# Ranking the nodes' segments during the sort's tail and the attention

## The chip, the cores and the metric

The kernel runs on one core of one Trainium2 chip. What is compared is the device time in microseconds (us) of one launch. The engines are TensorE (PE in the profile; PEld is its weight load), VectorE (DVE), ScalarE (ACT), GpSimd (POOL) and SyncE (SP), which here only issues DMAs. Each engine works through its own list of instructions in order; the lists meet in semaphores.

## What is computed

An input x of 128 samples x 128 tokens x 64 joints x 3 goes through a tokenizer (three convolutions with layer norms), an attention block and a graph-routed mixture of experts:

```python
h = _L0_tok_ref(x, ...)                            # 16384 tokens of 64
h = h + _L0_attn_ref(_layernorm(h, axis=-1), ...)
h = h + _L0_ffn_ref(_layernorm(h, axis=-1), ..., L0_ffn_edge_index)
```

The last term is a graph attention over 16384 nodes and 262144 random edges (edge_index, 2 x 262144 of int32), and its four scores per node choose two of four experts:

```python
h = (x_flat @ W_gat).reshape(M, HEADS, NUM_EXPERTS)
a_src = (h * att_src).sum(-1)
a_dst = (h * att_dst).sum(-1)
e = jax.nn.leaky_relu(a_src[src] + a_dst[dst], negative_slope=0.2)
e_max = jax.ops.segment_max(e, dst, num_segments=M)
ee = jnp.exp(e - e_max[dst])
denom = jax.ops.segment_sum(ee, dst, num_segments=M)
msg = h[src] * (ee / (denom[dst] + 1e-16))[:, :, None]
agg = jax.ops.segment_sum(msg, dst, num_segments=M)
...
topk_s, topk_i = jax.lax.top_k(scores, TOP_K)
out = out + g[..., None] * (hh @ W2[ei] + b2[ei])  # for each expert ei
```

## The kernel before

Four stages run one after the other, each with its own buffers and its own instruction lists: `tokenizer_and_sort`, `attention`, `graph`, `mix_experts`. The stages are barriers: the next one starts when every engine has finished the last one, DMAs included.

**Tokenizer and sort.** 16 groups of 8 samples (GB = 8) pass through the convolutions, a few pipeline steps apart; each convolution's input is split on DVE into a rounded part and a rest by `split_layer` (a cast, L172, and a subtraction, L174), which waits for POOL's gain and shift (L463). Beside it DVE sorts the edges. An edge is one 32-bit key, the destination in its upper 14 bits and the source in its lower 14, held as 128 rows of 2048 keys. The bitonic passes (`stage`, L206: two or four min/max operations) are DVE's too; after each pass `between()` counts, and with every fourth pass it calls the next split. So the split of the last layer and group is called in the middle of the last passes, and the passes after it stand behind it in DVE's list. Exchanges between partitions are DMAs of SP.

**Attention.** A pipeline of 18 steps over 16 groups of 8 x 128 tokens: step s works on group s in its first phase (A: norm, projections of q and kv), on group s-1 in its second (B) and on group s-2 in its third (C: MLP, new h, the norm called z, the graph's per-node table). PE and SP run the middle steps in hardware loops (Fori), and so do ACT, POOL and DVE (`run`). POOL has 13 operations in a step, in this order: the adds h + x and + bias (L899, L901), the power and product of the second norm (L904, L906, which make n2, the MLP's input), qexp (L911), powers and product of the first norm (L915 to L920), qsoft (L924), nA (L928), the norm z (L932, L934), one add (L937). Each waits for DVE's statistics (L985 and others). The table that the graph stage reads, 20 numbers per node, goes to DRAM (`node_src`) and, split in two planes of high and low bits, stays in SBUF; the four destination scores go to DRAM (`node_dst`).

**Graph, the rank stage.** Ahead of its loop the stage finds for each of the 16384 nodes where its segment of sorted edges ends. For 512 nodes at a time DVE compares a ramp with each row's last destination (`rows_not_above`, L1614); PE multiplies that with the step between neighbouring columns (`row_step`, 2048 wide, L1355), so that a column of the product holds the keys' destinations of the row in which the node's segment ends; DVE (L1627) and ACT (L1439) count the ones not above the node, half of the columns each. This is 128 tiles of 128 nodes with four matmuls of 512 columns each. From the counts come `end_i` (last edge), `count` (number of edges; zero is masked) and `start_i` (first edge). The stage also makes the transposed rows of sources (`src_rows`, by 16 transposes), the flags of equal neighbours (`keep`, L1564), and 4 MB of zeros in DRAM (`dst_at_start`), into which POOL scatters the nodes' scores at their segments' starts, 128 indirect DMAs (L1305). The shift of each row's neighbours to the partition beside it is a DMA over 127 partitions (L1276 among them).

**Graph, the loop.** The edges are worked through in 32 chunks of 64 columns (CW = 64, CHUNKS = 32). For each column the 20 numbers of 128 sources are needed. Two ways fetch them:

- POOL gathers columns by one indirect DMA each (L1295), 40 a chunk (DMAC) and all 64 in the first three chunks (ALL_DMA = 3): 3 x 64 + 29 x 40 = 1352. SP copies what was gathered to a ring of 7 chunks (`serve`, L1271).
- PE picks the other 24 columns (PEC) of chunks 3 to 31 out of the planes, in batches of two columns, 12 batches a chunk (NB): ACT and DVE make one-hot masks (`make_hot`, `pick`), and PE multiplies 16 times 512 columns per batch (`gather_rows`, L1390); ACT evacuates (L1510). There are 29 x 12 = 348 batches.

Between the batches PE computes the experts' hidden layer and output (`experts`, L1369 and L1378: 64 groups of four 512-column matmuls, or of 16 of 64 columns, dealt over the batches by `expert_step`). DVE also works on the ring: score, maximum and exponents per chunk, and the segmented scans (L1771) with the places of their pieces in a table by `scan_slots`; the first scan runs at chunk FIRST_SCAN = 7, and chunks in TWO_SCANS = (11, 15, 19, 23, 27) have two, so that the last scans end soon after the last chunk.

POOL's list in this stage is: gathers of chunks 0 to 2, a wait for `indices` (start_i and end_i), 128 scatters, one gather of the first scores, gathers of chunks 3 to 31. After the loop the rows are joined, and `mix_experts` gathers each node's state at the end of its segment and mixes the experts.

## Time and profile before

| | before |
|---|---|
| median of 3 runs | 3920.5 us (3916.34 to 3940.28) |
| the profiled execution's own time | 3930.7 us |
| its span | 3929.0 us |
| PE busy | 3061.1 us, 78% (14002 matmuls) |
| DVE busy | 2613.8 us, 67% (5175) |
| POOL busy | 2626.8 us, 67% (2312) |
| ACT busy | 1999.8 us, 51% (5581) |

A share of busy time is an average over four stages with different limits, so it says little here. The stages are told apart by windows of the span, and in each window by the engine that never waits, or by what the others wait for. In the timeline a line is one instruction, or several alike in a row (x and their number): its start in us, its duration in us, engine, line, operation, output and input. In square brackets stands how long its engine had been idle before it, and who released it.

### The profile page before, as it was taken

Reading aid. Unit: us, or ns where it says so; the run is one execution under the profiler, and the core shown is the slowest. Engines: PE = TensorE matmul, PEld = TensorE weight load, DVE = VectorE, ACT = ScalarE, POOL = GpSimd, SP = SyncE. Lnnn points to the kernel's source line nnn. Section 1 sums busy time; section 2 is a strip of 40 time slices with the busy share of each in tenths; the row PEclk is TensorE's granted clock in tenths of the full one; section 3 lists DMA queues with packets and bytes.
Section 4 is the critical chain, followed back from the end, with each engine's and each line's share of the span. In section 5 each row is a group of like instructions: output and inputs, shape, how many; then the busy total and the mean of one; then the engine's idle time right before and its main releaser. Section 6 shows DMA issues by size and latency. Waiting matters only on the chain. (4 is left out here: it accounts for less than half of the span.)

```text
span 3929.0 us, 45114 instructions
## 1 busy us (share of the span) xinstructions
PE 3061.1 (78%) x14002; PEld 2389.6 (61%) x14002; DVE 2613.8 (67%) x5175; ACT 1999.8 (51%) x5581; POOL 2626.8 (67%) x2312
## 2 busy tenths in 40 slices
PE   5899898989548888836889999999999799696000
PEld 4677676767437766624468777777777577575000
DVE  5798786777425555438955677777777577576267
ACT  3576666666335555506755555555555355453012
POOL 4677777777334445347767777777777777777584
PEclk9999999999768888758999999999999899898555
DMA  2000000011011111031111222333323323232633
GB/s 89 9 22 27 19 22 19 22 33 30 22 40 36 35 31 33 16 81 28 15 62 48 70 74 74 82 94 90 82 66 81 80 52 91 56 79 45 117 123 73
DMA packets 189693, 213.14 MB, mean 54 GB/s; under 512 B 127364, under 2 KB 158675, under 8 KB 181939
## 3 DMA queue, kind: packets, MB, share of 16 engines
q10 hardware_dynamic: 23328, 121.12, 8.6%
q1 hardware_dynamic: 114386, 73.40, 7.3%
q0 software_dynamic: 51776, 16.27, 5.3%
q8 instruction: 84, 1.38, 0.1%
q14 instruction: 119, 0.97, 0.1%
HBM read 120.45 MB, written 70.01 MB: 48 GB/s over the span
## 5 line engine op out<-in xcount | busy, mean ns | idle before, releaser
L1295 POOL DMA_INDIRECT gathered<-scratch_node_src,gather_index x1352 | 1339.5, 991 | 426.4 <-issue 411.7
L1390 PE MATMUL rows_ps<-table_plane,window_hot 128*128 128x512 f32 x5568 | 1343.2, 400 | 118.6 <-ACT quarter_rows L1510 101.5
L1390 PEld LDWEIGHTS rows_ps<-table_plane,window_hot 128*128 128x128 f32 x5568 | 1051.8, 191 | 405.8 <-issue 147.5
L303 PE MATMUL conv_out<-conv_in,w_conv 128*128 128x512 f32 x3600 | 900.5, 413 | 177.9 <-DVE conv_in L174 127.3
L303 PEld LDWEIGHTS conv_out<-conv_in,w_conv 128*128 128x128 f32 x3600 | 703.0, 196 | 375.0 <-issue 150.8
L1457 ACT ACTIVATE near_squared<-source_rows,window_rows 128x256 f32<-128x256 f32 x696 | 315.3, 502 | 366.1 <-PE rows_ps L1390 350.9
L1689 DVE COPY_PREDICATED rows_ps<-window_bits,rows_ps 128x512 f32<-128x512 int32 (+1 forms) x696 | 387.4, 557 | 16.4 <-PE rows_ps L1390 4.4
L1674 DVE TENSOR_SCALAR window_hot<-source_rows,window_rows 128x256 fp32r<-128x256 f32 x696 | 226.0, 366 | 255.3 <-PE rows_ps L1390 255.1
L206 DVE TENSOR_TENSOR keys<-keys 128x1024 f32<-128x1024 f32 x232 | 332.6, 1474 | 40.0 <-DMA keys<-keys 37.2
L1510 ACT ACTIVATE quarter_rows<-rows_ps 128x256 f32<-128x256 f32 x348 | 132.6, 381 | 257.5 <-DVE rows_ps L1689 249.6
L1460 ACT ACTIVATE window_hot<-near_squared,one_column 128x512 fp32r<-128x512 f32 x348 | 251.8, 724 | 11.4
L375 ACT ACTIVATE relu<-relu,stat 128x128 f32<-128x128 f32 (+1 forms) x384 | 158.5, 503 | 169.6 <-POOL stat L446 169.6
L201 DVE TENSOR_TENSOR keys<-keys 128x512 f32<-128x512 f32 x220 | 189.5, 922 | 1.5
L457 POOL TENSOR_TENSOR relu<-relu,ln_gain 128x1024 f32<-128x1024 f32 (+1 forms) x48 | 144.7, 3014 | 65.1 <-ACT relu L375 64.6
L366 ACT ACTIVATE act_dump<-relu,stat 128x128 bf16<-128x128 f32 (+1 forms) x384 | 155.4, 408 | 46.1 <-POOL stat L434 46.1
L2054 POOL DMA_INDIRECT segment_rows<-scratch_edge_state,end_index x128 | 140.4, 1097 | 38.7 <-issue 38.2
L1305 POOL DMA_INDIRECT scratch_dst_at_start<-node_dst_scores,start_index x128 | 129.4, 1011 | 51.6 <-issue 41.9
L1470 ACT ACTIVATE expert_hidden<-expert_hidden_ps,b_expert 128x512 f32<-128x512 f32 x128 | 81.1, 685 | 131.0 <-PE expert_hidden_ps L1369 130.9
L444 POOL TENSOR_TENSOR stat<-stat,minus_half 128x8 f32<-128x8 f32 x64 | 137.7, 2151 | 5.0
L1771 DVE TENSOR_TENSOR_SCAN state<-rescale_and_weight,state,weighted 128x64 f32<-128x64 f32 x512 | 138.8, 355 | 0.1
L440 POOL TENSOR_TENSOR stat<-stat,inverse_width 128x8 f32<-128x8 f32 x64 | 37.1, 579 | 145.7 <-ACT act_dump L366 145.3
L353 ACT ACTIVATE relu<-conv_out,conv_bias 128x192 f32<-128x192 f32 (+1 forms) x256 | 95.9, 392 | 62.5 <-PE conv_out L303 50.3
(337 smaller groups left out, 4865.6 us busy)
## 6 DMA issues: line engine op xcount, KB each, us to landing
source_rows<-scratch_src_rows ACTq DMA_DIRECT2D x29, 1536.0 KB
scratch_edge_state<-state ACTq DMA_DIRECT2D x32, 768.0 KB
gathered<-scratch_node_src,gather_index POOLq DMA_INDIRECT x1352
scratch_expert_out<-expert_out ACTq DMA_DIRECT2D x16, 1024.0 KB, 4.0
x_raw<-in_x_dram ACTq DMA_DIRECT2D x16, 768.0 KB, 4.2
ring<-gathered SPq DMA_DIRECT2D x29, 400.0 KB, 3.0
scratch_res<-normed ACTq DMA_DIRECT2D x16, 512.0 KB, 2.6
res_group<-scratch_res SPq DMA_DIRECT2D x16, 512.0 KB
```

The source lines that it names most:

```text
L201: did(nc.vector.tensor_tensor(b[:, up, h], a[:, up, 0], a[:, up, 1], ALU.min if up == h else ALU.max))
L206: did(nc.vector.tensor_tensor(b[:, h], a[:, 0], a[:, 1], ALU.max if h else ALU.min))
L303: m = nc.tensor.matmul(out[:, bank, :].rearrange("p (b j) -> p b j", j=J), wt(a), src[par][:, b, :, dd, kh:kh + J], start=(i == 0 and q == ...
L366: o = act.activation(dump[k][:, b, :], src[:, b, :], ACT.Square, bias=stat[k][:, 1, b:b + 1], accum_out=stat[k][:, 2, b:b + 1])
L375: o = act.activation(src[:, b, :], src[:, b, :], ACT.Identity, scale=stat[k][:, 4, b:b + 1], bias=stat[k][:, 5, b:b + 1])
L457: nc.gpsimd.tensor_tensor(src[:, :, :], src[:, :, :], wide(k, gains[k]), ALU.mult).then_inc(S(f"gain{k}"), 1)
L1295: pool.indirect_dma_start(stage[par][:, f, :], None, d["node_src"], off(ap=idx[par][:, f:f + 1], axis=0))\
L1390: m = mm(gps[b % 2][:, t, :], pick_hot[b % 2][:, k, 128 * t:128 * t + 128], planes[plane][:, k, :, :].rearrange("p h c -> p (h c)"), start ...
L1457: m = act.activation(near[b % 2][:, k, :], src_row[c % 2][:, 128 * BT * b:128 * BT * (b + 1)], ACT.Square, bias=lo_of[:, 1, 2 + k:3 + k])
L1460: act.activation(pick_hot[b % 2][:, 2:4, :], near[b % 2][:, :, :], ACT.Relu, scale=-1.0, bias=one_col[:, :]).then_inc(S("hot_near"), 1)
L1674: m = v.tensor_scalar(pick_hot[b % 2][:, k, :], row_of, lo_of[:, 0, k:k + 1], None, ALU.is_equal)
L1689: v.copy_predicated(rows[:, :, 0:w], mask, rows[:, :, w:2 * w]).then_inc(S("halved"), 1)
```

## The change

The rank stage is taken out of `graph` and done in a coarser and a finer part in the two stages before it.

1. *Sort's tail* (`tokenizer_and_sort`). `between()` no longer calls the last split; the sort ends first. Then DVE takes every 64th key of each row (32 samples a row, BLOCK = 64), and PE ranks the 16384 nodes against the samples alone: 128 matmuls of 32 columns, 16 of them to a PSUM bank (`rank(i)`, 8 banks). DVE compares, reduces and adds per bank. The result is, per node, the block of 64 keys in which its segment ends (`block_of`). Four banks (EARLY_BANKS) stand ahead of the last split on DVE and of the last convolution step on PE, four behind. SP stores the sorted keys to DRAM.
2. *Attention.* POOL, DVE and SP have their steps written out. POOL issues 128 indirect DMAs (`look_up`) that fetch each node's block of 64 keys (256 bytes): 26 ahead of its first step, then 12 a step, in four shares of three between its own operations (`between(s, share)`), to step 8. DVE counts the keys below the node's bound for 8 tiles of 128 nodes at a time (`count_in_block`), at the end of its list of a step. In steps 1 to 4 it makes `keep`, the first and last destinations and the first segment's length (`destinations`), in step 8 the ends, in step 9 the starts; the shift of neighbours is SP's, at its step 9 (SHIFTED). From step 10 on POOL issues scatters in the same places. The transposes of the sources stand between PE's step 0 and 1, `src_rows` is stored after SP's step 1, and SP clears `dst_at_start` ahead of its first step. DVE copies each group's destination scores to SBUF (`nd`).
3. *Graph.* No rank stage. ALL_DMA is 0, so all 32 chunks have 40 gathers and 12 batches: 1280 gathers, 384 batches. POOL's list is: gathers of chunk 0, the scatters that are left, the first scores, gathers of chunks 1 to 31. FIRST_SCAN is 4 and TWO_SCANS (12, 20).

The core of the diff (the rest is buffers, semaphores and the removed rank stage):

```diff
-        "c_node": np.stack([128 * (p[None, :] % 32) + p[:, None], 128 * (p[None, :] % 32) + p[:, None] + 0.5], 1).astype(np.float32),
+        "c_bound": (KEY_TOP + ((128 * p[None, :] + p[:, None] + 1) << NODE_BITS)).astype(np.int32).view(np.float32),
...
 def tokenizer_and_sort(nc, d, keys, block_of, blocks_below):
...
-                if rest == 0 and at < len(splits):
+                if rest == 0 and at < len(splits) - 1:
                     split_layer(*splits[at])
...
+            v.tensor_scalar(sample_i[:, :], ordered[:, BLOCK - 1:EP:BLOCK], NODE_BITS, NODES - 1, ALU.logical_shift_right, ALU.bitwise_and).then_inc(S("sample"), 1)
...
+            def rank(i):
+                for g in range(4 * i + 2, min(4 * i + 6, NODES // RANKED)):
+                    rows_not_above(g)
...
+                v.tensor_tensor(not_above[:, :, 0:SAMPLES - 1], bank[:, :, 0:SAMPLES - 1], own, ALU.is_le).then_inc(S("not_above"), 1)
+                dve.wait_ge(S("not_above"), i + 1)
+                v.tensor_reduce(counted[:, :], not_above[:, :, 0:SAMPLES - 1], AX.X, ALU.add).then_inc(S("counted"), 1)
+                dve.wait_ge(S("counted"), 2 * i + 1)
+                v.tensor_tensor(blocks_below[:, BANK * i:BANK * (i + 1)], counted[:, :], bank[:, :, SAMPLES - 1], ALU.add).then_inc(S("counted"), 1)
+
+            for i in range(EARLY_BANKS):
+                rank(i)
+            split_layer(*splits[-1])
+            for i in range(EARLY_BANKS, B // BANK):
+                rank(i)
...
+            sp.dma_start(next_sample[0:127, :], sample[1:128, :]).then_inc(S("next_sample"), 16)
+            sp.dma_start(d["sorted_keys"].rearrange("(p f) -> p f", p=128), keys[cur[0]][:, :]).then_inc(S("sorted_out"), 16)
...
+                    m = nc.tensor.matmul(c1[:, i % D, SAMPLES * q:SAMPLES * (q + 1)], rows_le[g % 2][:, at:at + 128], steps[:, b // SPAN, :], start=True, stop=True)
...
+GATHERS = (26, 12)
+SCATTERS = 12
+BATCH = 8
+SHIFTED = (B - GATHERS[0] + GATHERS[1] - 1) // GATHERS[1]
...
+            def look_up(many):
+                for b in range(looked_up[0], min(NODES // 128, looked_up[0] + many)):
+                    if b == 64:
+                        pool.wait_ge(S("src_rows"), 16)
+                    if b == 96:
+                        pool.wait_ge(S("first_len"), 1)
+                    pool.indirect_dma_start(blocks[:, b, :], None, d["sorted_keys"].rearrange("(k e) -> k e", e=BLOCK), off(ap=block_of[:, b:b + 1], axis=0)).then_inc(S(f"block_in{b // BATCH}"), 16)
+                    looked_up[0] = b + 1
...
+            def between(s, share):
+                many = GATHERS[1] * (share + 1) // 4 - GATHERS[1] * share // 4
+                if looked_up[0] < gathers_until(s):
+                    look_up(min(many, gathers_until(s) - looked_up[0]))
+                elif s > SHIFTED + (share == 0):
+                    scatter(s, SCATTERS * (share + 1) // 4 - SCATTERS * share // 4)
+
+            look_up(GATHERS[0])
...
             def step(s, par, a, b_, c):
                 A, B, C = s, s - 1, s - 2
+                between(s, 0)
                 if c:
...
                     tt(hx[:, :, :], hx[:, :, :], over(mlp_b[:, :]), ALU.add).then_inc(S("hx"), 1)
+                    between(s, 1)
...
+                between(s, 2)
                 if a:
...
+                between(s, 3)
                 if c:
...
+            def count_in_block(i):
+                tiles = slice(BATCH * i, BATCH * (i + 1))
+                dve.wait_ge(S(f"block_in{i}"), 16 * BATCH)
+                after(dve, S("in_block"), i)
+                v.tensor_tensor(below[:, :, :], blocks[:, tiles, :], bound[:, tiles].unsqueeze(2).broadcast_to([128, BATCH, BLOCK]), ALU.is_lt).then_inc(S("below"), 1)
+                dve.wait_ge(S("below"), i + 1)
+                v.tensor_reduce(in_block[:, tiles], below[:, :, :], AX.X, ALU.add).then_inc(S("in_block"), 1)
...
+                for i in range(gathers_until(s - 1) // BATCH if s else 0, gathers_until(s) // BATCH):
+                    count_in_block(i)
...
-ALL_DMA = 3
+ALL_DMA = 0
...
-FIRST_SCAN = 7
-TWO_SCANS = (11, 15, 19, 23, 27)
+FIRST_SCAN = 4
+TWO_SCANS = (12, 20)
```

## Rows read from the trace of the kernel before

**Rows 1.** Windows by stage: busy us (instructions) per engine, PEclk, DMA share, GB/s.
```profile
0.00:1102.00 1102.00, 900.51 (x3600) 703.00 (x3600) 772.53 (x593) 649.01 (x2817) 728.59 (x485) 0.92 0.09 28
1102.00:1713.00 611.00, 482.35 (x2892) 390.73 (x2892) 309.28 (x657) 292.98 (x703) 262.60 (x210) 0.79 0.14 32
1713.00:1994.00 281.00, 171.29 (x658) 105.04 (x658) 225.04 (x387) 156.65 (x265) 207.24 (x198) 0.80 0.27 52
1994.00:3602.00 1608.00, 1505.55 (x6847) 1190.46 (x6848) 1131.48 (x3106) 855.35 (x1620) 1225.45 (x1246) 0.97 0.28 72
```
**Rows 2.** Windows in the gather loop, PE and PEld of L1390 alone.
```profile
2200.00:2400.00 200.00, 175.22 (x740) 136.94 (x739) 1.00 0.29 73
3000.00:3400.00 400.00, 298.21 (x1199) 231.77 (x1197) 0.91 0.30 78
```
**Rows 3.** POOL's gathers and scatters: ns min/median/max, first and last start; DVE's waits.
```profile
L1295 POOL DMA_INDIRECT gathered<-scratch_node_src,gather_index x1352: 940/944/2663, 1717.3 to 3649.9; - x194
...
  DVE score_sum L1728: 105.0, 7
...
L1305 POOL DMA_INDIRECT scratch_dst_at_start<-node_dst_scores,start_index x128: 982/982/1666, 1986.9 to 2157.0; - x128
```
**Rows 4.** Timeline of DVE, the end of the scans.
```profile
3654.89 0.68 DVE L1728 TENSOR_TENSOR score_sum<-ring,dst_scores 128x256 f32<-128x256 f32 x1 [29.57 <-DMA ring<-gathered]
...
3665.68 1.08 DVE L1771 TENSOR_TENSOR_SCAN state<-rescale_and_weight,state 128x64 f32<-128x64 f32 x4
```
**Rows 5.** Timeline of PE, the start of the graph stage.
```profile
1734.20 3.68 PE L1327 MATMUL rows_ps<-ident,expert_hidden 128*128 128x128 f32 x16 [27.84 <-DMA source_attention<-in_att_dram]
```
**Rows 6.** Timeline of PE in the gather loop.
```profile
3474.10 1.13 PE L1369 MATMUL expert_hidden_ps<-zT_in,w_expert 64*128 64x512 f32 x4
...
3516.03 1.89 PE L1378 MATMUL expert_out_ps<-w_expert,expert_hidden 128*128 128x64 f32 x16
...
3568.31 22.23 PE L1390 MATMUL rows_ps<-table_plane,window_hot 128*128 128x512 f32 x96 [0.32 <-ACT quarter_rows L1510]
```
**Rows 7.** Timeline of DVE in the sort's tail.
```profile
1014.49 0.68 DVE L172 CAST conv_in<-relu 128x1024 fp32r<-128x1024 f32 x1
...
1055.40 2.81 DVE L172 CAST conv_in<-relu 128x1024 fp32r<-128x1024 f32 x1 [29.50 <-POOL relu L463]
1058.25 3.24 DVE L174 TENSOR_TENSOR conv_in<-relu,conv_in 128x1024 fp32r<-128x1024 f32 x1
1061.41 11.94 DVE L206 TENSOR_TENSOR keys<-keys 128x1024 f32<-128x1024 f32 x10
```
**Rows 8.** Groups by line: count, busy us, mean ns, idle before.
```profile
L1614 DVE TENSOR_SCALAR rows_not_above<-source_rows,last_destination 128x512 fp32r<-128x512 f32 x32 | 15.7, 492 | 0.0
```
**Rows 9.** Timelines of SP and DVE: a DMA over 127 partitions, and what waited.
```profile
1979.91 0.67 SPq L1276 DMA_DIRECT2D quarter_rows<-quarter_rows  x1
...
1985.16 0.29 DVE L1641 TENSOR_TENSOR edge_count<-quarter_rows 128x128 f32<-128x128 f32 x1 [2.88 <-DMA quarter_rows<-quarter_rows]
```
**Rows 10.** Timeline of POOL in the attention: its first operation, and one step.
```profile
1131.14 1.65 POOL L915 TENSOR_TENSOR statA<-statA,minus_one_half 128x8 f32<-128x8 f32 x1 [28.55 <-DVE statA L985]
...
1434.08 1.27 POOL L899 TENSOR_TENSOR h_plus_x<-h,x 128x512 f32<-128x512 f32 x1 [1.63 <-DVE x L1059]
...
1440.11 1.65 POOL L904 TENSOR_TENSOR statC<-statC,minus_one_half 128x8 f32<-128x8 f32 x1 [3.41 <-DVE statC L985]
...
1450.85 1.64 POOL L915 TENSOR_TENSOR statA<-statA,minus_one_half 128x8 f32<-128x8 f32 x1 [5.02 <-DVE statA L985]
...
1459.88 1.64 POOL L932 TENSOR_TENSOR statC<-statC,minus_one_half 128x8 f32<-128x8 f32 x1 [2.58 <-DVE statC L985]
```
**Rows 11.** Timeline of DVE: one operation 2047 wide.
```profile
1721.93 2.28 DVE L1564 TENSOR_TENSOR same_segment<-keys 128x2047 f32<-128x2047 int32 x1
```
**Rows 12.** Windows of two attention steps, columns as in rows 1.
```profile
1194.00:1232.00 38.00, 33.74 (x184) 27.87 (x183) 19.28 (x41) 18.34 (x44) 16.40 (x14) 0.73 0.15 31
1402.00:1434.00 32.00, 26.63 (x188) 20.83 (x187) 19.70 (x41) 18.34 (x44) 16.35 (x13) 0.95 0.20 40
```

## What the change should do to the time: the prediction

> **What bounds the kernel now.** I read the windows by stage first. [rows 1] show tokenizer with sort to 1102 us, attention to 1713, then 281 us (the rank stage) to the first gather matmul at 1994, and the gather loop to 3602; 327 us of join and mix follow. In the loop PE is busy 1505.6 of 1608 us and looks like the bound; the 102 idle us are not spread evenly. [rows 2] give the rate of the 16 matmuls (L1390) that make one batch: 740 in 200 us near 2300, so 4.32 us a batch, but 1199 in 400 us after 3000, so 5.34 us, against 4.62 on average (1608 / 348 batches). The tile query says why: DVE waits 105.0 us for gathered rows [rows 3]. POOL issues them one indirect DMA at a time: 1160 of them stand between 2159.7 (two issues after the start of the last scatter, 2157.0) and the last start, 3649.9, so 1.286 us each [rows 3], without a pause. So in the second half of the loop POOL is the bound, through DVE, and PE waits. The end shows it plainly: PE is done at 3602, DVE then idles 29.6 us for the last chunk, starts at 3654.9 and ends its scans at 3666.8 [rows 4]. All that follows (262 us) is fixed.
>
> POOL is late because its queue holds work in this order: 192 gathers (3 chunks of 64), a wait for the ranks until 1986.9, 128 scatters, then 1160 gathers [rows 3]. The rank stage thus costs twice: as 281 us ahead of the loop, and as POOL's late start.
>
> **The change, part by part.** I carry one shift d, by which the graph stage starts later than now.
>
> *Graph stage, POOL.* It starts at 1717.3 + d. Chunk 0 has now 40 gathers: 51.4, and 4 for the first three slow ones, whose maximum is 2.66 [rows 3]. Scatters: between() in attention can issue 9 in step 10 and 12 in each of steps 11 to 17, 93 in all, so 35 stay: (2157.0 - 1986.9) / 127 = 1.34 each, 47, and 1.3 for the first scores. Then 31 x 40 = 1240 gathers x 1.286 = 1595. End: 3416 + d. As now, DVE follows 3.9 + 11.9 us behind the last gather [rows 4]: 3432 + d.
>
> *Graph stage, PE.* The first matmul can't stand at the start: 9 constants, two loads of source rows and the memsets come first. Now the constants arrive at 1734.2, 21 us after the stage's begin, with three more of them and 4 MB of clears in the queues [rows 5]; I take 22 for all, so 1735 + d. There are 384 batches in place of 348, as chunks 0 to 2 are no longer all DMA. The expert matmuls stay 64 x 1.13 + 64 x 1.90 = 194 us in all [rows 6], 0.56 a batch now and 0.50 then. With scans running and POOL not yet late a batch takes 4.32 - 0.06, some 4.27: 1640 us, and 16 for two chunks with two scans (five now). PE ends at 3391 + d, and DVE needs 35 more (3666.8 - 29.6 - 3602): 3426 + d. The bare matmuls (6 batches in 22.23, [rows 6]) and the experts' are the floor, 1616; now's mean of 4.62 is the ceiling, 1774.
>
> So POOL and PE end within 6 us of each other; as two chains couple I take 3435 + d, against 3666.8. The graph stage gives 232 - d.
>
> *Sort's tail.* Now DVE idles 29.5 us before the last split while 10 passes (11.9 us) wait behind it [rows 7]. They go first: sorted at 1037.9. The set-up follows: about 20 ops of 0.2, two rows_not_above of 0.49 [rows 8], and a DMA over 127 partitions; the same form with 512 B a row landed 5.2 us after issue [rows 9]. Some 7 us. Each of 4 banks is four rows_not_above (2.0), two 496-wide ops (0.69 each, as the 512-wide ones) and an add, with handshakes 4 to 5.3: 16 to 21. The split starts at 1061 to 1066 and not 1055.4. The cast in it took 2.81 and the subtraction 3.24 beside POOL's gain and shift; the cast of the same width takes 0.68 beside an idle POOL [rows 7]. Later they are out of POOL's way, which returns up to 4. Net 1 to 7; I take 5. The other 4 banks (18 us) lie beside the last layer's normalisation. The store of the sorted keys is hidden there too.
> The Trainium skill's GPSIMD Engine Reference, section 1 (Specifications), says that POOL shares its SBUF interfaces with VectorE and contends with two-input and two-port operations; by it the new DMAs in attention could slow DVE as well. No row separates such a cost for indirect DMAs, and the sum has none.
>
> *Attention, start.* POOL's first op starts at 1131.1 [rows 10]. 26 lookups of one block each (256 B a row; only gathers of 80 B are in the trace, 1.25 to 1.34 with their gap) go ahead, and 6 more in step 0: 32 x 1.28 = 41 us from 1113.8, so 1155: +24. 16 transposes and their copies between step 0 and 1: +5 (the 16 took 3.7 in the rank stage, [rows 5]).
>
> *Attention, steps.* 12 indirect DMAs a step in four shares of 3 x 1.28 = 3.8 us. In the step shown POOL's idle gaps are 1.6 before L899, 3.4 before L904, 5.0 before L915 and 2.6 before L932 [rows 10]. L932 feeds the z transposes that stand ahead of the projection: +1.3. L899 and L904 together have 5 us of gap; other steps have somewhat more before L899, and POOL is ahead of x1 by part of what the share costs, so I take 7.8 us of cover for 7.7 us of DMAs and 2.5 of the adds (1.27 each): +2.4 on n2, on which ACT's whole row of gelus hangs. So a full step gains 3.7. DVE's count of 8 tiles is two 512-wide ops, 1.4, and lies in the same front; most of it is under the 2.4. Steps 1, 3, 5 and 7 do worse: they count up to tile 48, 72, 96 and 120, while POOL has issued 44, 68, 92 and 116 by then; the missing ones stand behind x1, a share and two adds of the next step. DVE waits until about 9 us after x1, and counts: +7.9 in place of 2.4. The 2048-wide ops on destinations (up to 2.3, [rows 11]) add 4 over steps 2 and 4. Step 9 has no DMA, step 10 three shares. Sum: four stalled fronts 32, fronts of steps 3 and 5 with wide ops 8, other full fronts 17, z 1.3 x 9 = 12 (a slow step's gaps are longer and hide it), steps 1, 9 and 10 5: 74.
>
> *Clock.* [rows 12]: a step at granted clock 0.95 takes 32 us, one at 0.73 takes 38. Six of 16 are slow now. Each longer wait of PE makes a fall to 1.2 GHz likelier, above all the four stalls; if 4 of the 10 fast steps turn slow: +25.
> The Trainium skill, TensorE: Matmul & The Clock Gate, Part 1, holds that the throttled clock is the resting state and that activity lifts it. It speaks against this change; if it held in every step, the term would be 60 and not 25.
>
> d = 5 + 24 + 5 + 74 + 25 = 133. The profiled execution would go from 3929 to 3929 - 232 + 133 = 3830 us. The shown median of 3920.5 lies 10 below the profiled run's 3930.7 (8.5 below its span), so 3821.
>
> **Rivals.**
> 1. *Attention hides the lookups better.* POOL is idle some 15.6 of 32 us a step [rows 12], and if the clock holds and fronts and z merge, the steps add 45 in place of 99: 3767. Against it: POOL's own 16.4 and the 15.4 of 12 DMAs leave nothing over in a 32 us step.
> 2. *Attention takes nearly all.* The clock is low in each step (+35 more) and lookups cost 1.6 (now's three first gathers took 2 to 2.7) while 4 MB of clears run: +30: 3886. That six of sixteen steps are at 0.73 or less now speaks for it a little. The rule of the Trainium skill's TensorE page, cited above, points this way too.
> 3. *Slower than before.* The loop doesn't leave its mean: had POOL's lateness not been what sets 4.62 (but DVE's own work, 70% busy in [rows 1]), 36 batches more cost 166, and only the 259 us between 1994 and the new start go: 3920.5 - 259 + 166 + 133 = 3960. It decides as soon as a batch takes more than 4.5 us. The 105 us of waits for gathered rows, and 4.32 where there are none, speak against it.
> 4. *It doesn't do what it says*: the rank work reappears as a wait at the graph stage's start (source rows landing late). 30 us there would hit PE alone, which has 6 us of slack: 3845.
>
> **How the numbers follow.** Forecast with its own spread (3785 to 3860, rival 4 in it): 0.55. Rival 1: 0.17. Rival 2: 0.2. Rival 3: 0.08. About 1% (39 us) is what a measurement of this kernel can tell from no change. Faster by more than that means below 3881: the forecast, rival 1 and a small part of rival 2 have it, 0.77; same 0.15; slower 0.08. Range 3760 to 3895: it holds the forecast, most of rival 1 and over half of rival 2; rival 3 is left out.
>
> **What would show it.** Graph stage's first gather near 1850; its first matmul some 18 us later, and the loop 1640 to 1680 long, PE's rate near 4.3 throughout; DVE's wait for gathered rows under 30 us in all, POOL's last gather within 30 us of PE's last matmul. Attention 735 to 750 us long (611 now), with a DVE wait of 4 to 6 us for edge blocks in four steps, and steps of 35 us or 40 us by the clock. The last split at 1061 to 1066. It would be wrong if attention's length were under 690 or over 790, or if a batch took over 4.5 us with POOL ahead.

## The result, and the profile after

| | before | changed |
|---|---|---|
| median | 3920.4 us (4 runs, 3916.3 to 3940.3) | 3823.7 us (4 runs, 3817.3 to 3830.8) |
| ratio | | 0.9746, 95% interval 0.9717 to 0.9775 |
| span of the profiled execution | 3929.0 us | 3828.9 us |
| PE busy | 3061.1 us, 78% | 3100.0 us, 81% |
| DVE / POOL / ACT busy | 2613.8 / 2626.8 / 1999.8 us | 2559.9 / 2680.3 / 1925.0 us |

The kernel is 2.5% faster, 97 us, although it does more on PE and POOL. Windows by stage of the changed kernel (columns as in [rows 1]):

```profile
0.00:1112.00 1112.00, 928.74 (x3728) 729.96 (x3728) 805.06 (x672) 648.92 (x2817) 727.36 (x487) 0.91 0.09 29
1112.00:1842.00 730.00, 523.71 (x2908) 425.27 (x2908) 360.62 (x724) 294.97 (x706) 496.58 (x430) 0.72 0.17 40
1842.00:1865.00 23.00, 0.60 (x2) 0.11 (x2) 7.98 (x35) 3.56 (x8) 14.21 (x15) 0.50 0.57 184
1865.00:3537.00 1672.00, 1645.94 (x7424) 1289.13 (x7424) 1213.38 (x3305) 932.16 (x1765) 1275.85 (x1301) 1.00 0.29 73
```

Against [rows 1]: the tokenizer takes 10 us more, the attention 730 in place of 611, the 281 us ahead of the loop are 23, and the loop takes 64 us more for 36 batches more. The sum is 10 + 119 - 258 + 64 = -65; the other 35 us are behind the loop, where the stretch after 3537 has 292 us in place of 327, since DVE no longer waits there for the last gathered rows. PE is busy 1646 of the loop's 1672 us, at the full clock. Two windows with PE and PEld of the gather matmuls alone (L1579, formerly L1390), the same as [rows 2]:

```profile
2200.00:2400.00 200.00, 177.95 (x741) 137.72 (x739) 1.00 0.31 81
3000.00:3400.00 400.00, 357.01 (x1485) 276.52 (x1484) 1.00 0.32 81
```

Early and late the rate is now the same, 4.32 and 4.31 us a batch; 5.34 was [rows 2]'s late one. The gathers and the scatters left in the graph stage (rows as [rows 3]), and behind them PE's waits in the loop (total us, times, longest):

```profile
L1517 POOL DMA_INDIRECT gathered<-scratch_node_src,gather_index x1280: 940/944/1692, 1846.5 to 3537.7; - x183
...
L1522 POOL DMA_INDIRECT scratch_dst_at_start<-node_dst_scores,start_index x35: 982/982/1168, 1896.7 to 1941.2; - x35
```

```profile
PE rows_ps L1579 <- ACT quarter_rows L1684: 22.7, 23, 3.6
PE rows_ps L1579 <- DVE window_hot L1765: 7.3, 1, 7.3
```

No engine waits for gathered rows any more. POOL starts its list 129.2 us later than [rows 3] and ends it 112 us earlier. The sort's tail on DVE (timeline; against [rows 7]):

```profile
1054.12 8.80 DVE L306 TENSOR_SCALAR rows_not_above<-ramp,last_destination 128x512 fp32r<-128x512 f32 x4
...
1068.69 0.69 DVE L192 CAST conv_in<-relu 128x1024 fp32r<-128x1024 f32 x1
1069.41 1.23 DVE L194 TENSOR_TENSOR conv_in<-relu,conv_in 128x1024 fp32r<-128x1024 f32 x1
```

Four compares took 8.80 us, while POOL multiplied and added beside them (its products run from 1052.8 to 1062.6); two of the same form at 1049.8, with POOL idle, took 0.88 together. The split came at 1068.7. The start of the attention on POOL (against [rows 10]):

```profile
1111.68 0.52 POOL L1051 MEMSET qsoft<- 128x512 f32 x1
1123.49 1.10 POOL L1065 DMA_INDIRECT edge_blocks<-scratch_sorted_keys,block_of_node  x1 [11.28 <-DMA w_att<-in_att_dram]
...
1163.08 0.95 POOL L1065 DMA_INDIRECT edge_blocks<-scratch_sorted_keys,block_of_node  x1 [0.30 <-issue]
1164.05 1.68 POOL L1116 TENSOR_TENSOR statA<-statA,minus_one_half 128x8 f32<-128x8 f32 x1
```

POOL idles 11.3 us for a weight and then issues 32 lookups before its first operation. The add that makes x (one a step, x16) gives the length of the steps: first and last start before, then changed:

```profile
L1059 DVE TENSOR_TENSOR x<-bank,u_plus_bias x16: 691/692/692, 1164.5 to 1671.0; 128x512 f32<-128x512 f32 x16
```

```profile
L1269 DVE TENSOR_TENSOR x<-bank,u_plus_bias x16: 690/691/692, 1203.3 to 1799.5; 128x512 f32<-128x512 f32 x16
```

Fifteen steps take 596.2 us in place of 506.5: 39.7 and not 33.8 each. More than half of it lies in the stretch from x to its centred copy (cenC), which the next step's norm, MLP and keys hang on: summed over the 15 steps it is 118 us and was 65, so 53 of the 90 us. DVE, then POOL, in the step at 1577:

```profile
1576.77 0.69 DVE L1269 TENSOR_TENSOR x<-bank,u_plus_bias 128x512 f32<-128x512 f32 x1 [4.01 <-PE bank L956]
...
1578.27 2.04 DVE L1279 CAST table_plane<-table_group 128x64 fp32r<-128x64 f32 x2
...
1582.69 0.69 DVE L1188 TENSOR_TENSOR cenC<-x,statC 128x512 f32<-128x512 f32 x1
```

```profile
1577.88 0.97 POOL L1077 DMA_INDIRECT scratch_dst_at_start<-node_dst_scores,start_index  x1 [0.30 <-issue]
1578.87 1.28 POOL L1098 TENSOR_TENSOR h_plus_x<-h,x 128x512 f32<-128x512 f32 x1
```

The third indirect DMA pushes POOL's add (L1098) onto DVE's two small casts, and these end when the add does: 2.04 us. (Before, in the step of [rows 10], the add had started first and the casts took 0.95.) From x to cenC it is 5.9 us here, in steps with a count 6.6 to 12.6; before, 4.4 to 4.9 in all steps but the first. In four steps DVE stops in this stretch for blocks of keys, for 3.0, 2.9, 2.8 and 3.8 us, the first as follows:

```profile
1210.55 0.69 DVE L1290 TENSOR_TENSOR keys_below<-edge_blocks,node_bounds 128x512 f32<-128x512 f32 x1 [3.03 <-DMA edge_blocks<-scratch_sorted_keys,block_of_node]
```

A step also depends on the clock. Two steps with the same work (12 scatters, no count), columns as in [rows 12]:

```profile
1577.00:1613.00 36.00, 27.68 (x183) 21.99 (x183) 20.97 (x42) 18.33 (x44) 29.82 (x26) 0.88 0.20 35
1684.00:1724.00 40.00, 36.73 (x184) 29.77 (x183) 20.30 (x41) 18.34 (x44) 29.49 (x26) 0.67 0.08 19
```

Call a step slow where its mean granted clock is 0.75 or less: 5 of the 15 steps between first and last x were slow before, 8 are now; the mean granted clock over the 15 steps fell from 0.83 to 0.75.

### The profile page after: what moved, and what is told of

Read it like the earlier page. It is cut to its first block and busy times, and to the rows that moved or that the text cites. A ratio compares the mean times of both kernels' runs of the same rounds, so it can differ in the third digit from the quotient of the medians.

```text
span 3828.9 us, 44538 instructions
## 1 busy us (share of the span) xinstructions
PE 3100.0 (81%) x14066; PEld 2444.9 (64%) x14066; DVE 2559.9 (67%) x5162; ACT 1925.0 (50%) x5472; POOL 2680.3 (70%) x2368
## 5 line engine op out<-in xcount | busy, mean ns | idle before, releaser
L1517 POOL DMA_INDIRECT gathered<-scratch_node_src,gather_index x1280 | 1255.3, 981 | 404.5 <-issue 389.8
L1579 PE MATMUL rows_ps<-table_plane,window_hot 128*128 128x512 f32 x6144 | 1483.6, 400 | 30.0 <-ACT quarter_rows L1684 22.7
L1579 PEld LDWEIGHTS rows_ps<-table_plane,window_hot 128*128 128x128 f32 x6144 | 1150.7, 189 | 357.8 <-issue 62.3
L1631 ACT ACTIVATE near_squared<-source_rows,window_rows 128x256 f32<-128x256 f32 x768 | 348.5, 502 | 457.6 <-PE rows_ps L1579 457.2
L1765 DVE TENSOR_SCALAR window_hot<-source_rows,window_rows 128x256 fp32r<-128x256 f32 x768 | 248.7, 365 | 302.0 <-PE rows_ps L1579 300.6
L1780 DVE COPY_PREDICATED rows_ps<-window_bits,rows_ps 128x512 f32<-128x512 int32 (+1 forms) x768 | 427.1, 556 | 17.9 <-PE rows_ps L1579 4.7
L1634 ACT ACTIVATE window_hot<-near_squared,one_column 128x512 fp32r<-128x512 f32 x384 | 277.6, 723 | 12.5
L1684 ACT ACTIVATE quarter_rows<-rows_ps 128x256 f32<-128x256 f32 x384 | 146.7, 382 | 156.4 <-DVE rows_ps L1780 144.4
L1065 POOL DMA_INDIRECT edge_blocks<-scratch_sorted_keys,block_of_node x128 | 131.7, 1029 | 45.3 <-issue 33.0
L1795 DVE COPY_PREDICATED quarter_rows<-window_bits,quarter_rows 128x768 f32<-128x768 int32 (+2 forms) x192 | 129.2, 673 | 4.8 <-ACT quarter_rows L1684 0.5
```

The source lines that it names most:

```text
L1517: pool.indirect_dma_start(stage[par][:, f, :], None, d["node_src"], off(ap=idx[par][:, f:f + 1], axis=0))\
L1579: m = mm(gps[b % 2][:, t, :], pick_hot[b % 2][:, k, 128 * t:128 * t + 128], planes[plane][:, k, :, :].rearrange("p h c -> p (h c)"), start ...
L1631: m = act.activation(near[b % 2][:, k, :], src_row[c % 2][:, 128 * BT * b:128 * BT * (b + 1)], ACT.Square, bias=lo_of[:, 1, 2 + k:3 + k])
L1634: act.activation(pick_hot[b % 2][:, 2:4, :], near[b % 2][:, :, :], ACT.Relu, scale=-1.0, bias=one_col[:, :]).then_inc(S("hot_near"), 1)
L1765: m = v.tensor_scalar(pick_hot[b % 2][:, k, :], row_of, lo_of[:, 0, k:k + 1], None, ALU.is_equal)
L1780: v.copy_predicated(rows[:, :, 0:w], mask, rows[:, :, w:2 * w]).then_inc(S("halved"), 1)
```

## The experiments

Their medians stand beside the changed kernel's 3823.7 (ratio 0.9746); the kernel before had 3923.8 to 3927.0 beside them, so a difference of a few us means nothing.

**What sets the loop's rate.** The kernel before, with one scatter:

```diff
-            for b in range(B):
+            for b in range(1):
                 pool.indirect_dma_start(d["dst_at_start"], ...
```

> The kernel before, with one scatter of destination scores instead of 128 (the other 127 are left out, so the scores at segment starts are mostly zeros). Everything else, the rank stage too, is as it was. Theory (POOL's late start sets the loop's mean of 4.62 us a batch): POOL's list ends 127 x 1.34 = 170 us earlier, at 3480, which is before PE; PE runs its 348 batches at the 4.35 us that the changed kernel's loop shows, 1994 + 1514 = 3508 plus a few us; the scans end 35 us later at 3543 in place of 3667, so the total falls by about 120 us, to some 3800. Rival (the loop's mean rate belongs to DVE's or PE's own work): only the last 29.6 us that DVE waits for the last chunk go, so 3890 or more, with PE still idle for 100 us or more in the loop.

Measured 3839.1 us, ratio 0.979 (0.975 to 0.983): 85 us lower. POOL's gathers and PE's waits in the loop:

```profile
L1295 POOL DMA_INDIRECT gathered<-scratch_node_src,gather_index x1352: 940/944/2719, 1724.7 to 3486.4; - x194
```

```profile
PE rows_ps L1390 <- ACT quarter_rows L1510: 44.3, 27, 5.5
PE rows_ps L1390 <- ACT window_hot L1460: 17.0, 1, 17.0
```

The last gather is 163.5 us earlier. The 348 batches took from 2002.0 to 3540.5, 4.42 each with the first wait in, against 4.62. So POOL's lateness was what stretched the loop; the rival, with 30 us at most, falls. Of the forecast 120 us some 35 did not come: this execution's attention was 7 us longer, so the loop began 8 us later, and in the loop PE waited 44 us for the evacuation, twice as long as in the changed kernel's. That this wait comes from the old table of scans, with five double chunks, was not tried.

The changed kernel with the old balance:

```diff
-ALL_DMA = 0
+ALL_DMA = 3
-FIRST_SCAN = 4
-TWO_SCANS = (12, 20)
+FIRST_SCAN = 7
+TWO_SCANS = (11, 15, 19, 23, 27)
```

> The changed kernel with the loop's old balance: ALL_DMA 3 (1352 gathers, 348 batches), FIRST_SCAN 7, five chunks with two scans. Theory: POOL's list sets the end. 1846.5 + 86 (chunk 0, 64 gathers) + 48 (35 scatters and the first scores) + 1288 x 1.286 = 3637 for the last gather, scans 16 us later at 3653 in place of 3568: 85 us slower than the changed kernel, about 3908, and hardly better than the kernel before although the whole rank stage is gone. PE idles some 240 us in the loop. Rival (PE's batches set the end): 36 batches fewer save 36 x 4.36 = 157 us: about 3667.

Measured 3896.6 us, ratio 0.993 (0.991 to 0.995): 73 us slower than the changed kernel with 36 batches less.

```profile
L1517 POOL DMA_INDIRECT gathered<-scratch_node_src,gather_index x1352: 940/944/1679, 1841.2 to 3620.5; - x194
...
  DVE score_sum L1819: 198.7, 14
```

DVE waits 199 us for gathered rows. Taking the rank stage out is worth 0.7% by itself, and 2.5% with the work shifted from POOL to PE.

How far apart the two chains now are:

```diff
-                    for b in (2 * j, 2 * j + 1):
-                        for ex in range(EXPERTS):
+                    for b in (2 * j + 1,):
+                        for ex in (EXPERTS - 1,):
```

> The changed kernel with 7 of 8 of the experts' output products left out of the loop (so the experts' outputs are mostly not computed); nothing else is touched. It takes 121.1 x 7/8 = 106 us of work from PE and none from POOL or DVE. Theory (in the changed loop POOL and PE end within some us of each other): POOL's last gather stays at about 3538, becomes the end, and the scans end 16 us after it, near 3554 in place of 3568.5: 14 us lower, 3810. Rival 1 (PE alone is the bound, POOL has slack): up to 100 us lower. Rival 2 (DVE's or ACT's own work sets the 4.35 us a batch): no change, with PE idle 106 us more.

Measured 3799.9 us, 24 lower. The attention of this execution happened to be 17.5 us shorter, so the graph stage is read from its own start: first gather 1829.0, last 3514.5, and the last chunk begins with

```profile
3519.44 0.68 DVE L1819 TENSOR_TENSOR score_sum<-ring,dst_scores 128x256 f32<-128x256 f32 x1 [32.66 <-DMA ring<-gathered]
```

From the first gather to the end of the scans it is 1702 us against 1722: 106 us less of PE's work give 20, because POOL is next. The forecast of 14 holds within 6; that PE alone is the bound is ruled out.

**What the attention's steps pay for.** DVE's counts moved:

```diff
                 if b_:
+                    destinations(s)
+                    for i in range(counted_by(s - 1), counted_by(s)):   # min(128, 12 * s + 32) // 8
+                        count_in_block(i)
                     dve.wait_ge(S("proj_ps"), B + 1)
```

> The changed kernel, with DVE's counting and its operations on destinations moved from the end of an attention step (ahead of the second norm of the next) to the place before the add that makes x, where DVE waits 4 us for PE in each step; a tile is counted only when POOL has issued it in the same step. Theory (DVE's added work lies in the front that the next step's norm, MLP and keys hang on): 9 counts x 1.4, four stalls x 3.1, some 7 us of wide operations leave the front, 32 us in all, a little of the clock comes back: total 25 to 45 us lower, about 3790; the time from x to its centred copy falls from 6.9 to 5.5 us. Rival (POOL's DMAs in the front and ahead of z, and the clock, make the steps long): at most 10 us lower.

Measured 3788.6 us (3777.3 to 3801.8), ratio 0.967 (0.963 to 0.971): 35 us lower. First and last x:

```profile
L1272 DVE TENSOR_TENSOR x<-bank,u_plus_bias x16: 681/692/692, 1200.0 to 1754.3; 128x512 f32<-128x512 f32 x16
```

The 15 steps take 554.3 us and not 596.2. The stretch from x to cenC stays at 4.6 to 6.3 us in every step but the first. No DMA was taken away. The stretches from x to cenC sum to 80 us and not 118, which is 38 of the 42 us won. So about 40 of the 90 us that the steps had grown by were DVE's counting in the wrong place; the kernel's median gives 35, and as the same steps vary by 15 us from kernel to kernel (below), no finer figure is shown.

No scatters in the steps:

```diff
-SCATTERS = 12
+SCATTERS = 0
```

> The changed kernel with no scatters in the attention; all 128 stand in the graph stage. Theory: the steps from the tenth on go back from 36 (39.8 at the low clock) to 32.5 us on average 4 us less, 25 to 30 us in all, by z coming earlier and by DVE's first cast of the table no longer standing behind POOL; the graph stage's POOL list grows by 93 x 1.34 = 125 us and is the bound by 90: the scans end near 3655 and the total is about 3910. Rival (those steps are long for another reason, the copy of scores or the clock alone): the steps stay at 36 to 37 us and the total is about 3935.

Measured 3896.1 us. The graph stage's gathers and two steps that had 12 scatters each:

```profile
L1518 POOL DMA_INDIRECT gathered<-scratch_node_src,gather_index x1280: 940/944/1702, 1802.1 to 3616.4; - x183
```

```profile
1560.00:1592.00 32.00, 26.65 (x180) 21.48 (x179) 19.45 (x41) 18.34 (x44) 16.35 (x13) 0.90 0.18 38
1592.00:1623.00 31.00, 25.97 (x183) 21.05 (x181) 19.32 (x41) 18.34 (x44) 16.34 (x13) 0.94 0.19 38
```

The last seven steps take 228.7 us against 259.8, 4.4 less each (3.5 where the clock is alike: 32.3 us at 0.90, 35.8 at 0.88); from x to cenC it is 4.5 us again, though DVE still copies the scores there. POOL's list from first gather to last grows from 1691 to 1814 us, and it sets the end, as forecast. The first gather is 44 us earlier, the span 65 us longer: 93 scatters cost 31 to 44 us in the attention (11 of these lie in steps that had none) and 110 in the graph stage.

POOL's DMAs placed otherwise, on top of the moved counts:

```diff
-                    between(s, 1)        # behind x's adds
...
                     tt(cenC[:, :, :], cenC[:, :, :], wide(stC[:, 4, :]), ALU.mult).then_inc(S("n2"), 1)
+                between(s, 1)
+SHARES = (2, 2, 5, 3)
```

> The kernel with the counts moved ahead of x, and POOL's 12 indirect DMAs a step placed otherwise: 2 ahead of x's adds, 2 behind the product of the second norm, 5 ahead of the first norm's powers, 3 ahead of z, in place of 3, 3 (behind the adds), 3 and 3. Theory: the third DMA ahead of x's adds pushes the first add onto DVE's two casts of the table, which end only when that add ends (2.04 us in place of 0.3 to 0.8), and this is what lengthens the front from 4.5 to 5.9 us; with two DMAs there the casts are back at 0.8 or less, the step is 1.5 us shorter, and 15 to 25 us come off 3788, so about 3770. Rival: the five DMAs (6.4 us) overfill the gap ahead of the first norm, which then delays qsoft and nT as much: 3785 or more.

Measured 3794.2 us (3792.2 to 3797.0), where 3788.6 was to be beaten: no gain. POOL in one step:

```profile
1580.58 1.67 POOL L1103 TENSOR_TENSOR statC<-statC,minus_one_half 128x8 f32<-128x8 f32 x1 [3.50 <-DVE statC L1195]
...
1592.62 0.97 POOL L1078 DMA_INDIRECT scratch_dst_at_start<-node_dst_scores,start_index  x1 [0.30 <-issue]
1593.61 1.69 POOL L1116 TENSOR_TENSOR statA<-statA,minus_one_half 128x8 f32<-128x8 f32 x1
```

The stretch from x to cenC is back at 4.5 to 5.5 us and POOL waits 3.5 us for the second norm, but the first norm's power (L1116) now starts without a gap behind five DMAs, and 15 steps take 553.6 us as before. The rival holds, as far as one step shows it: the delay went from one gap to the next.

**The clock.** Three unread products in PE's longest wait:

```diff
                 if b_:
+                    after(pe, S("OT_sb"), B)
+                    for _ in range(3):
+                        mm(B6[:, :], w_qkv_g[:, 1, :], nT[1 - par][:, :], **one)
                     pe.wait_ge(S("ET"), B + 1)
```

> The changed kernel with three products more per attention step on PE (512 columns each, about 1 us at the full clock, results never read), put where PE waits longest, ahead of the transposes of expkT (83.8 us in 15 steps, 5.6 a step). No wait and no data of the kernel changes. Theory (the waits are what lets the granted clock fall to its lower level, and a step at the lower clock is 4 to 6 us longer): with 3 us of the wait filled, fewer of the 15 steps stand at a mean clock of 0.75 or less than the 8 of the changed kernel, and 4 of them won back give 15 to 20 us: 3805 to 3809. Rival (the clock's fall does not hang on this wait): the same number of slow steps, no change, or 5 to 15 us slower, as three products take 5.7 us at the lower clock and outlast the wait there.

Measured 3802.4 us (3793.2 to 3809.4), ratio 0.968 (0.963 to 0.973): 21 us lower with more work on PE. First and last x, and PE's wait at that place, which was 83.8 us in all:

```profile
L1272 DVE TENSOR_TENSOR x<-bank,u_plus_bias x16: 690/691/693, 1202.3 to 1774.3; 128x512 f32<-128x512 f32 x16
```

```profile
PE bank L865 <- ACT expkT L997: 41.6, 14, 7.2
```

The 15 steps of the changed kernel, then of this one, as windows:

```profile
1203.00:1800.00 597.00, 476.51 (x2673) 385.38 (x2672) 323.37 (x642) 273.12 (x657) 417.60 (x355) 0.75 0.15 31
```

```profile
1202.00:1774.00 572.00, 485.40 (x2755) 378.15 (x2754) 319.56 (x641) 273.65 (x657) 418.31 (x354) 0.82 0.15 32
```

Four steps are slow in place of 8, and the mean granted clock of the 15 is 0.82 and not 0.75. They take 572.0 us, 24 less in these two traces. Five kernels have the same steps: the changed one, new_old_balance, fewer_expert_products, two_early_banks and lookups_before_weights. Theirs take 581.6 to 596.2 us, with 5 to 9 steps at 0.75 or less and a mean clock of 0.75 to 0.77, so this run stands outside their spread. Only work for PE was added, so the low clock is a cost of its own, and filling PE's wait is what raised it here. The Trainium skill, TensorE: Matmul & The Clock Gate, Part 1, says that the throttled clock is the resting state and activity lifts it; this run agrees with it. It is not the only thing that moves the clock: fewer_lookups_first, below, has 0.82 as well without any added work.

**The two ends of the sort and the attention.** Two banks early:

```diff
-EARLY_BANKS = 4
+EARLY_BANKS = 2
```

> The changed kernel with two banks of the ranking ahead of the last split in place of four. Theory: the split stood behind banks 3 and 4, whose compares were slowed beside POOL (2.2 us each in place of 0.49) and which ended at 1068.7; with two banks DVE is done at 1054 and waits for POOL until about 1057, the split takes 6 us beside POOL in place of 1.9, the last convolution starts near 1064 in place of 1070.7, and six banks (27 us) fit beside the normalisation behind it. 6 to 8 us lower: about 3817. Rival: the two banks moved behind end after the normalisation and the stage ends when it did, or later: no change, up to 5 us more.

Measured 3822.0 us: no change. The last convolution did start at 1062.9, 7.8 us earlier, but POOL's first operation of the attention came only 3.0 us earlier, since DVE's ranking ended behind the last normalisation (POOL's ended at 1099.5), with this operation:

```profile
1106.82 0.23 DVE L345 CAST block_of_node<-blocks_below 128x128 uint32<-128x128 f32 x1
```

Lookups ahead of the wait for the weights:

```diff
-            pool.wait_ge(S("w_in"), 16 * 14)
-            pool.wait_ge(S("pool_ready"), 2)
...
             look_up(GATHERS[0])
+            pool.wait_ge(S("w_in"), 16 * 14)
+            pool.wait_ge(S("pool_ready"), 2)
```

> The changed kernel with POOL's first 26 lookups ahead of its wait for the attention's weights, in place of behind it. Theory: POOL's list sets the start of the attention; it idled 11.3 us for the last weight's DMA (to 1123.5) before lookups that need none of the weights, so its first operation comes 11 us earlier, about 1153, and the total is 11 us lower, 3812. Rival: the lookups and the 15 weight loads share the DMA engines, so the loads land later and DVE and PE with them: under 5 us lower.

Measured 3813.0 us (3809.9 to 3816.5), 10.7 lower. The first lookup is issued at 1111.1 (the first two take 2.3 and 1.7 us), and

```profile
1153.88 1.68 POOL L1116 TENSOR_TENSOR statA<-statA,minus_one_half 128x8 f32<-128x8 f32 x1
```

is 10.2 us earlier than in the changed kernel. The theory holds.

**Put together.** Counts moved, lookups first, two early banks, and the shares moved too:

> Counts ahead of x, shares placed otherwise, two early banks, and lookups ahead of the wait for the weights, together. Theory: the places are apart and the gains add up: 3770 - 7 - 11 = 3752, with the graph stage as it is (its loop 1670 us long, PE over 98% busy). Rival: what the attention gains in waits it gives back by a lower clock in other steps, so that the sum of gains is cut by half: about 3787.

Measured 3785.9 us (3780.8 to 3787.3), where 3752 was forecast. 24 of the missing 34 us are the gain that the moved shares alone had not brought. Of the 18 us forecast for the two ends, the first x came 6.3 us earlier than in shares_moved, and the steps take 553.8 us as there. The rival's number (3787) fits, its reason (a lower clock) is not seen. The same without the moved shares:

> The changed kernel with the counts ahead of x, lookups ahead of the weights' wait, and two early banks; POOL's shares as in the changed kernel. From the single runs: 3788.6 - 10.7 - 1.7 = 3776, if the gains add up; if the two at the attention's start cover each other, 3778 to 3785. Faster than the kernel before by 3.7%, than the changed kernel by 1.2%.

Measured 3789.8 us (6 runs, 3778.6 to 3791.1), ratio 0.965 (0.962 to 0.967). And that with

```diff
-GATHERS = (26, 12)
+GATHERS = (17, 13)
```

> As the kernel with three parts kept, with 17 lookups ahead of the attention's first step and 13 in each in place of 26 and 12. Theory (POOL is full in every step, so a DMA costs its 1.28 us wherever it stands): the start gives 9 x 1.28 = 11.5 us, nine steps take 1.3 us more each, no change within 4 us. Rival (POOL has room in the steps at the low clock): 8 to 12 us lower.

Measured 3763.2 us (3758.8 to 3766.6), ratio 0.959 (0.956 to 0.962): the fastest, 4.1% under the kernel before and 60 us under the changed one. First and last x of three_kept, then of this one:

```profile
L1272 DVE TENSOR_TENSOR x<-bank,u_plus_bias x16: 681/692/693, 1191.9 to 1760.3; 128x512 f32<-128x512 f32 x16
```

```profile
L1272 DVE TENSOR_TENSOR x<-bank,u_plus_bias x16: 691/692/692, 1178.1 to 1728.4; 128x512 f32<-128x512 f32 x16
```

It was to be the same within 4 us, or by the rival 8 to 12 lower; it is 27 lower than three_kept, so neither was right. The start gained 13.8 us (forecast 11.5). The steps should have lost 12 and gained 18: three of them are slow, in place of eight of three_kept, at a mean clock of 0.82 and not 0.76. Five steps with 13 lookups at a clock of 0.81 to 0.87 do take 36.9 us on average, where four with 12 at 0.84 to 0.89 take 35.8, so the price of a DMA is there, and the clock outweighs it. Three_kept misses its sum (3776) by 14 us: its start gave 8.1 us and not 12.4, and its steps take 568.5 us, eight of them slow, with 476 us of PE busy; where the counts alone were moved it is 554.3 us, seven slow steps and 464 us for the same matmuls. The sum of gains failed mostly on the clock, and why one spacing of the steps keeps the clock up better than another stays open.

## Why the prediction was right, and where it was off

Forecast 3821, measured 3823.7. The terms, as the trace of the changed kernel has them:

- *Graph stage.* 232 us less was forecast, 227 measured: the scans end at 3568.5, 98.3 before the 3666.8 of [rows 4], with a start 129.2 later. POOL's last gather 3416 + 129 = 3545 forecast, 3538 measured; PE 3391 + 129 = 3520 forecast, 3534 measured. So PE is 14 us later than forecast: a batch with room takes 4.32 us as before and not 4.27. The term of the sum that failed here is the 0.06 taken off for the thinner experts' work, which did not show. The ends of POOL's chain and of PE's are as close as said (fewer_expert_products), and the reading on which it all hangs, that POOL's lateness and not DVE set 4.62, is shown by old_one_scatter and new_old_balance. Rival 3 is out.
- *Sort's tail.* Forecast 5 (1 to 7), measured 9.6 (POOL's first operation of the attention at 1111.6 and not 1102.0), 2.0 of it already there when PE's matmuls before the last step end (1035.7 and not 1033.7). The split came at 1068.7 and not at 1061 to 1066. The failed step is the price of the compares, 0.49 us from [rows 8]: four of them took 8.80 us beside POOL's products, 6.8 more than priced. The other direction came true: the split itself took 1.9 us and not 6. The Trainium skill, GPSIMD Engine Reference, 1. Specifications, says that POOL shares its SBUF interfaces with VectorE, with contention where DVE's instruction runs in a two-port mode or has two SBUF inputs. The trace agrees that DVE is held up beside POOL, here and at the casts in the attention; in which mode these one-input instructions ran it does not show. The prediction had cited it and left it out of the sum.
- *Attention's start.* Forecast 24 + 5, measured 23.3 (POOL's first power 1131.1 to 1164.1, less the 9.6) and 5.9 (the first x).
- *Steps and clock.* Forecast 74 + 25 = 99, measured 89.7; the attention as a whole took 730 us, just under the 735 to 750 that were named. The four stalls stand where they were put, with 2.8 to 3.8 us of idle and not 4 to 6. Per full step 3.7 us was forecast, 4.4 measured for scatters (some of it clock). But the front was put down to POOL's share of DMAs being late; in the step shown the second norm is 1.9 us later than before, and 1.4 of it is DVE's, its casts stopped by the add that the DMAs had pushed. The right size came by the wrong engine, and shares_moved failed for the same reason in reverse: with the casts freed, the DMAs filled the next gap. The clock turned three more of 15 steps slow, about as forecast, and filled_wait shows it to be a cost of its own: with the mean clock back from 0.75 to 0.82 (0.83 before) and every stall in place, 24 us came back, against the 25 of the forecast.

Rival 1 (attention hides the lookups, 3767) did not happen by itself, but its time can be had: 3763 with four edits, of which two_early_banks alone brought nothing that could be measured. Rival 2's slow clock in every step did not come, and rival 4's wait at the graph stage's start neither (23 us, of which 18.8 from the first gather to the first batch).

## What to carry to other kernels

Taking a stage away and shifting the loop's work paid a third of the stage's length, and a tenth without the shift: what it gave back had to be bought with DMAs in another stage, and most of the gain came from moving work between the two engines that end together, so count both queues to their ends before and after. Work slipped into another engine's pipeline belongs where that engine waits, not behind the operation on which the next step hangs: the same counts cost some 40 us more in one place than in the other. Where TensorE waits often, compare the granted clock of equal steps before adding up gains from single edits.

## What was not expected of the hardware

Two DVE casts of 128 x 64 took 0.30 us with POOL's add over, and up to 2.08 us beside it: in the changed kernel 14 of 16 such pairs had the add beside them, and each ended 0.06 to 0.17 us after the add, however long that took. In the kernel before 14 of 16 did the same, 0.14 to 0.17 us after it; a 128 x 512 compare took 0.49 us alone and 2.2 us on average beside POOL's products. Three useless products a step made the kernel 21 us faster. The same 15 attention steps took 581.6 to 596.2 us in five kernels that differ elsewhere, with 5 to 9 of them at a clock of 0.75 or less.
